# Pairwise field interactions: the first two halves made by turns, chunk by chunk, with another table of adds

## What was changed

The chunks of the first two halves are made in the order: first half `c` 0, second half `c` 0, first half `c` 1, second half `c` 1; from the third half on the order is as before. The second x tile comes in two pieces of 256 KB, like the first, and the transfers at the start are put in the order of use, with the second half's weights ahead of the second tile's first piece. Between the first two chunks and the next two stand 16 matmuls on zeros (two calls of `unread`), written into `rps`, which the first sum later starts anew. The table `PLAN` is another one: 47 chunks go to GpSimd in place of 42, 69 adds are by GpSimd in place of 76, 51 by DMA in place of 46, and 4 halves are unadded in place of 2 (the first, second, fifth and last, where it was the second and last). All engines step through the same new order.

```diff
@@ -86,25 +86,31 @@
 
 QUARTERS = [(0, 0), (0, 1), (1, 0), (1, 1)]
-CHUNKS = [(m, h, c) for m in range(NH) for h, c in QUARTERS]
-
-def chunks_before(m):
-    return 4 * m
-
-PLAN = ("guGgdGdGdGgGggdgDgdGgddGggDgDggdGdDDGggDggDgDgGdggDggDdGgGggdG"
-        "gdgDgdgGdgDgdGgdgDggDggDGgdgDgDgddGgdGgggDgDDGdggDgdGdGdgggggu")
+
+FIRST_CHUNKS = [(m, h, c) for c in range(2) for m in range(2) for h in range(2)]
+CHUNKS = FIRST_CHUNKS + [(m, h, c) for m in range(2, NH) for h, c in QUARTERS]
+
+def made_by(m):
+
+    return 6 if m == 0 else 4 * m + 4
+
+def chunks_of(m):
+    return [(i, h, c) for i, (n, h, c) in enumerate(CHUNKS) if n == m]
+
+PLAN = ("uuGGuDDGggdGGgdGdgdDgdgDGdGdgdGdgDdGGgdgDgggDgdGdgdGDggdGgDggg"
+        "GdgDgdGdGgdDgDgGddGGdGdgdGddGgDGddGGdGdGdGddGgDgGddGdggDgggggu")
 DMA_ADDS = {m for m in range(NH) if PLAN[m] in "dD"}
 UNADDED = {m for m in range(NH) if PLAN[m] in "uU"}
 
 def by_gpsimd(m, h, c):
-
-    return (h, c) == ((0, 0) if m else (0, 1)) and PLAN[m].isupper()
+    return (h, c) == (0, 0) and PLAN[m].isupper()
 
 def gpsimd_before(i):
...
@@ -152,11 +158,11 @@
 def transfers_in_order():
 
     out = []
-    for m in range(1, NH):
+    for m in range(2, NH):
         out.append((m - WLEAD, m, ("weights", m)))
     for k in range(XT):
         for b in range(2):
-            if (k, b) == (0, 0):
+            if k < 2 and b == 0:
                 continue
             users = halves_with_tile(k, b)
             free = max(halves_with_tile(k, 0)) + 1 if b else 0
...
@@ -276,13 +282,17 @@
                     wait_for_products(halves_with_multiplier(i - MBUF)[-1])
                 sp.dma_start(mult[:, i % MBUF], xm[g, :, :, b * HB:(b + 1) * HB]).then_inc(mult_loaded[i % MBUF], 16)
 
-            load_weights(0)
-
-            for h, c in QUARTERS:
+
+            for c in range(2):
                 part = slice(c * CH, c * CH + CH)
-                if h == 0:
-                    sp.dma_start(xs[:, 0, part], x[0, :, part]).then_inc(first_x_loaded[c], 16)
-                sp.dma_start(mult[:, 0, h, part], xm[HALVES[0][0][0], :, h, part]).then_inc(first_mult_loaded[h][c], 16)
+                for k in range(2):
+                    if c == 0:
+                        load_weights(k)
+                    sp.dma_start(xs[:, k, part], x[k, :, part]).then_inc(first_x_loaded[k][c], 16)
+                    if k == 0:
+                        for h in range(2):
+                            sp.dma_start(mult[:, 0, h, part],
+                                         xm[HALVES[0][0][0], :, h, part]).then_inc(first_mult_loaded[h][c], 16)
             for what in transfers_in_order():
                 if what[0] == "weights":
                     load_weights(what[1])
...
@@ -394,29 +404,30 @@
                 else:
                     pe.wait_ge(added, gpsimd_adds_before(m + 1))
 
-            def half(m):
+            def make_chunk(i):
+                m, h, c = CHUNKS[i]
                 job, b = HALVES[m]
                 slot = m % WBUF
-                pe.wait_ge(weights_loaded[slot], 16 * (m // WBUF + 1))
-                for k in sorted(tiles_of(job)):
-                    if (k, b) not in seen:
-                        seen.add((k, b))
-                        wait_for_x(pe, k, b)
-                for i, (h, c) in enumerate(QUARTERS, chunks_before(m)):
-                    if m == 0 and h == 0:
-                        pe.wait_ge(first_x_loaded[c], 16)
-                    if i >= TBUF:
-
-                        if by_gpsimd(*CHUNKS[i - TBUF]):
-                            pe.wait_ge(taken, gpsimd_before(i - TBUF + 1))
-                        else:
-                            pe.wait_ge(prod_ready, dve_before(i - TBUF + 1))
-                    if (h, c) == (1, 0) and m >= P1BUF and m - P1BUF not in UNADDED:
-
-                        wait_for_add(m - P1BUF)
-                    last = chunk(job, slot, h, c, i % TBUF)
-                    last.then_inc(t_ready, 1)
+                if (h, c) == (0, 0):
+                    pe.wait_ge(weights_loaded[slot], 16 * (m // WBUF + 1))
+                    for k in sorted(tiles_of(job)):
+                        if (k, b) not in seen:
+                            seen.add((k, b))
+                            wait_for_x(pe, k, b)
+                if m < 2 and h == 0:
+                    pe.wait_ge(first_x_loaded[m][c], 16)
+                if i >= TBUF:
+
+                    if by_gpsimd(*CHUNKS[i - TBUF]):
+                        pe.wait_ge(taken, gpsimd_before(i - TBUF + 1))
+                    else:
+                        pe.wait_ge(prod_ready, dve_before(i - TBUF + 1))
+                if (h, c) == (1, 0) and m >= P1BUF and m - P1BUF not in UNADDED:
+
+                    wait_for_add(m - P1BUF)
+                last = chunk(job, slot, h, c, i % TBUF)
+                last.then_inc(t_ready, 1)
 
             def sum_half(m):
                 group, place = place_of(m)
...
@@ -444,21 +455,29 @@
                                                     start=first and n == 1, stop=end and n == len(summed_products))
                 last.then_inc(half_summed, 1)
-
-            pe.wait_ge(zeros_ready, 1)
-            for _ in range(2):
+            def unread(banks):
+
                 for row in range(2):
                     for q in range(4):
                         rows = slice(E * row, E * row + E)
-                        nc.tensor.matmul(tps[32 * q:32 * q + 32, TBUF - 1, row, :], zeros[rows, 0:32], zeros[rows, :],
+                        nc.tensor.matmul(banks[32 * q:32 * q + 32, row, :], zeros[rows, 0:32], zeros[rows, :],
                                          start=True, stop=True)
+
+            pe.wait_ge(zeros_ready, 1)
+            unread(tps[:, TBUF - 1])
+            unread(tps[:, TBUF - 1])
             pe.wait_ge(ones_ready, 4)
 
-            seen = {(0, 0)}
+            seen = {(0, 0), (1, 0)}
             summed = 0
-            for m in range(NH):
-                half(m)
+            for i, (m, h, c) in enumerate(CHUNKS):
+                if (m, h, c) == (1, 0, 0):
+                    unread(rps)
+                    unread(rps)
+                make_chunk(i)
+                if i + 1 < made_by(m):
+                    continue
                 while summed < m and summed + lag_of(summed) <= m:
                     sum_half(summed)
                     summed += 1
...
@@ -470,19 +489,19 @@
         def _(dve):
             nc.vector.memset(zeros, 0.0).then_inc(zeros_ready, 1)
             seen = {(HALVES[0][0][0], 0)}
-            for m, (job, b) in enumerate(HALVES):
+            for i, (m, h, c) in enumerate(CHUNKS):
+                job, b = HALVES[m]
                 if (job[0], b) not in seen:
                     seen.add((job[0], b))
                     wait_for_multiplier(dve, m)
-                for i, (h, c) in enumerate(QUARTERS, chunks_before(m)):
-                    if by_gpsimd(m, h, c):
-                        continue
-                    if m == 0:
-                        dve.wait_ge(first_mult_loaded[h][c], 16)
-                    dve.wait_ge(t_ready, i + 1)
-                    into = prod1[:, m % P1BUF, c] if h else prod0[:, m % P0BUF, c]
-                    nc.vector.tensor_tensor(into, tps[:, i % TBUF], multiplier(m, h, c),
-                                            ALU.mult).then_inc(prod_ready, 1)
+                if by_gpsimd(m, h, c):
+                    continue
+                if m == 0:
+                    dve.wait_ge(first_mult_loaded[h][c], 16)
+                dve.wait_ge(t_ready, i + 1)
+                into = prod1[:, m % P1BUF, c] if h else prod0[:, m % P0BUF, c]
+                nc.vector.tensor_tensor(into, tps[:, i % TBUF], multiplier(m, h, c),
+                                        ALU.mult).then_inc(prod_ready, 1)
 
             dve.wait_ge(half_summed, NH)
             dve.wait_ge(sums_stored[1], 16 * (GROUPS_OF_SUMS - 1))
```

More of the change, by code:

```diff
@@ L217, in build @@
         mult_loaded = [sem(f"multipliers_{s}_loaded") for s in range(MBUF)]
-        first_x_loaded = [sem(f"first_x_chunk_{c}_loaded") for c in range(2)]
+        first_x_loaded = [[sem(f"first_x_{k}_chunk_{c}_loaded") for c in range(2)] for k in range(2)]
         first_mult_loaded = [[sem(f"first_multipliers_{h}_chunk_{c}_loaded") for c in range(2)] for h in range(2)]
@@ L238, in wait_for_x @@
         def wait_for_x(engine, k, b):
-            if (k, b) != (0, 0):
-                engine.wait_ge(x_loaded[k], 16 * (b + (k > 0)))
+            if k > 1 or b:
+                engine.wait_ge(x_loaded[k], 16 * (b + (k > 1)))
         def wait_for_multiplier(engine, m):
@@ L253, in wait_for_products @@
             def wait_for_products(m):
-                end = chunks_before(m + 1)
+                end = made_by(m)
                 sp.wait_ge(prod_ready, dve_before(end))
@@ L262, in load_weights @@
                 if m >= WBUF:
-                    sp.wait_ge(t_ready, chunks_before(m - WBUF + 1))
```

(11 more changed lines are left out.)

## The program it belongs to

```python
row, col = np.triu_indices(32, k=1)
p = x[:, row]
q = x[:, col]
out = jnp.einsum('bni,oni,bno->bn', p, kernel, q)   # (2048, 496), float32
```

## The kernel as it stood

| | |
|---|---|
| median of three runs | 564.25 us |
| the profiled execution: its time, its span | 564.26 us, 562.5 us |
| TensorE matmul (PE) busy | 552.7 us (98%), x9984 |
| VectorE (DVE) busy | 521.4 us (93%), x456 |
| GpSimd (POOL) busy | 488.8 us (87%), x173 |
| ScalarE (ACT) busy | 52.1 us (9%), x58 |
| PE `tps` / PE `rps` as shares of the chain that ended last | 76% / 19% |
| PE waiting for the DMA of an x tile | 3.2 us, once |
| adds by GpSimd, 128x2048 | x76, 4.592 us each |
| adds by DMA, 1024 KB | x46, 9.1 us from issue to landing |

### One profiled run, no edit

How to read it: one execution, slowest core, us unless ns; L and a number is a source line. 1 busy time by engine, 2 the same in 40 slices (tenths; PEclk the granted TensorE clock), 3 DMA queues, 4 the chain that set the end, 5 groups by cost and what they waited for, 6 DMA issues and landing times.

```text
span 562.5 us, 21228 instructions
## 1 busy us (share of the span) xinstructions
PE 552.7 (98%) x9984; PEld 198.4 (35%) x9984; DVE 521.4 (93%) x456; ACT 52.1 (9%) x58; POOL 488.8 (87%) x173
## 2 busy tenths in 40 slices
PE   6999999999999999999999999999999999999996
PEld 1322233333455433333333333353333333333332
DVE  3899999999999999999999999999999999999985
ACT  0001001000021000110001000011000101002000
POOL 1699999699989999999999799699996999899794
PEclk9999999999999999999999999999999999999999
DMA  8997258665899976879998569565779745979921
GB/s 270 405 319 159 58 151 179 143 142 121 183 204 245 316 167 144 264 192 233 321 279 199 124 140 220 113 152 124 177 163 205 172 125 113 195 175 235 224 52 40
DMA packets 36568, 104.67 MB, mean 186 GB/s; under 512 B 3840, under 2 KB 19712, under 8 KB 30592
## 3 DMA queue, kind: packets, MB, share of 16 engines
q0 software_dynamic: 6624, 48.24, 43.8%
q1 hardware_dynamic: 29712, 54.80, 29.9%
q10 hardware_dynamic: 144, 0.26, 0.1%
HBM read 50.86 MB, written 4.19 MB: 98 GB/s over the span
## 4 chain that ended last, share of the span: by engine, by line
PE 94%; DMA 1%; DVE 1%; POOLq 1%; POOL 1%; SPq 1%; issue 0%; DVEq 0%
PE tps L384 76%; PE rps L441 19%; DMA xs<-x_t 1%; DVE prod L484 1%; POOLq L195 1%; POOL prod L370 1%; SPq L285 0%; SPq L284 0%; SPq L265 0%; DVE sums L489 0%; DVEq L482 0%
## 5 line engine op out<-in xcount | busy, mean ns | idle before, releaser
L484 DVE TENSOR_TENSOR prod<-tps,mult 128x1024 f32<-128x1024 f32 x454 | 520.3, 1215 | 34.5 <-PE tps L384 33.1
L384 PE MATMUL tps<-xs,weights 64*32 64x512 f32 x7936 | 468.8, 592 | 3.6 <-DMA xs<-x_t 3.2
L370 POOL TENSOR_TENSOR prod<-prod 128x2048 f32<-128x2048 f32 x76 | 348.1, 4592 | 39.8 <-DVE prod L484 37.5
L384 PEld LDWEIGHTS tps<-xs,weights 64*32 64x32 f32 x7936 | 154.8, 106 | 291.0 <-DVE prod L484 147.6
L441 PE MATMUL rps<-prod,ones_quad 64*32 64x512 f32 x2016 | 136.9, 589 | 0.8 <-POOL prod L370 0.8
L356 POOL TENSOR_TENSOR prod<-prod,mult 128x1024 f32<-128x1024 f32 x42 | 105.8, 2520 | 3.5 <-ACT prod L326 3.5
L326 ACT ACTIVATE prod<-tps 128x1024 f32<-128x1024 f32 x42 | 43.1, 1027 | 405.9 <-PE tps L384 405.9
L441 PEld LDWEIGHTS rps<-prod,ones_quad 64*32 64x32 f32 x2016 | 43.4, 107 | 65.5 <-issue 60.8
L368 POOL DMA_DIRECT2D prod<-prod x46 | 40.3, 876 | 22.9 <-DVE prod L484 19.8
L315 ACT ACTIVATE sums<-rps 128x512 f32<-128x512 f32 x15 | 8.2, 596 | 100.5 <-PE rps L441 100.5
L453 PE MATMUL tps<-prod 64*32 64x512 f32 x32 | 3.7, 1056 | 1.5 <-DVE prod L471 1.5
## 6 DMA issues: line engine op xcount, KB each, us to landing
prod<-prod POOLq DMA_DIRECT2D x46, 1024.0 KB, 9.1
xs<-x_t SPq DMA_DIRECT2D x33, 512.0 KB, 9.7
weights<-w_t SPq DMA_DIRECT2D x124, 128.0 KB, 6.1
mult<-x_multipliers SPq DMA_DIRECT2D x15, 1024.0 KB, 9.2
sums_t<-sums SPq DMA_DIRECT2D x15, 256.0 KB, 4.2
mult<-x_multipliers SPq DMA_DIRECT2D x4, 256.0 KB, 6.7
xs<-x_t SPq DMA_DIRECT2D x2, 256.0 KB, 4.0
sums_t<-sums ACTq DMA_DIRECT2D x1, 256.0 KB, 2.6
```

The lines of the kernel that those rows point to most:

```text
L370: nc.gpsimd.tensor_tensor(total, total, other, ALU.add).then_inc(added, 1)
L384: last = nc.tensor.matmul(tps[32 * q:32 * q + 32, buf, row, :], weights[E * row:E * row + E, slot, at:at + 32], x_part(row, tile_of(row, f ...
L484: nc.vector.tensor_tensor(into, tps[:, i % TBUF], multiplier(m, h, c), ALU.mult).then_inc(prod_ready, 1)
```

## Timing with the edit

Change in run time: +0.39%.

The changed kernel takes 565.89 us, the median of 22 runs (562.42 to 570.84), beside 563.85 us for the kernel before (22 runs, 562.36 to 566.34). The ratio is 1.0039, with a 95% interval of 1.0022 to 1.0056: it is slower by 0.4%, where 561.6 us was forecast. The lowest times are the same, and it is the upper end that moved, by 4.5 us. The profiled execution took 563.14 us, 2.75 us less than the median, so its trace has the gain at the start in full and only a part of the loss.

A forecast was written before the change was run, and what follows sets the result against it. TensorE was taken to bound the kernel nearly everywhere. Gains of 1.3 us at the start and 1.4 us from the table, together 2.7 us, took 564.25 us to 561.6 us, range 558.6 to 565.0 us.

The forecast's parts named there:

- the unread matmuls fill the wait and keep the clock up: At the start, 16 unread matmuls of 1.7 us would fill TensorE's 3.17 us wait for the second x tile.
- the eighth chunk ends near 14.7 us instead of 17.76 us: At the start, filling the wait would let the first eight chunks end earlier, a gain of 3 us.
- 1.3 us remain at the start: At the start, the 3 us gain less two extra sums of 0.86 us, 1.7 us, leaves 1.3 us.
- one to two of 4 us of small stalls: From 22 to 102 us, taking 5.8 us of work off VectorE would win back one to two us.
- a gain of 1.4 us: The new table's term in the sum, for fewer small stalls behind VectorE from 22 to 102 us.
- The strongest way to the other side: Clock falls for eight chunks at the start, DMA adds cost 1.5 us of stalls: 567.5 us; any slowdown had chance 0.10.

## Afterwards

### Why the prediction was wrong

**The main cause.** The change is slower because its new table of adds and chunks costs more than its new start gains. With the new start and the old table the kernel took 562.17 us, 2.1 us under the kernel before. With the old start and the new table it took 569.32 us, 5.1 us over it. Together they are 565.89 us against 563.85 us, 2.0 us over it. That fits: 5.1 less 2.1 is 3.0 us, in which the extra sum of the first half, 0.86 us, is counted twice.

**What it is in the table.** Two more halves whose products are not added cost two sums of 0.86 us, an estimate from the trace. The rest, 3.4 us, goes when adds by DMA are taken out: with seven of the 51 given back to GpSimd, and nothing else changed, the kernel took 563.14 us instead of 566.49 us. Their number alone does not set it, for five more of them spread over the old table cost 1.5 us at most. They are also more crowded than before: of 120 stretches of five halves, 39 have three or more of them, where 21 had. Crowding goes with the time in five of six tables and is not shown to be the cause. The sixth, with the old table's adds and the new one's chunks, took 565.93 us, 3.8 us more than with the old chunks, at the old number and crowding; so how the chunks stand to the adds matters too. And 12 copies of 1024 KB that no engine waits for cost 4.3 us when GpSimd issues them, on the queue of the adds (566.43 us), but 0.9 us when SyncE does, on the queue of the loads (563.05 us), each over the same kernel without them (562.17 us).

**How it reaches TensorE.** Traces show three ways, all of them a transfer that lands late. The first is TensorE's own instructions. Two executions of the changed kernel, of 561.3 and 564.0 us span, differ between 142 and 222 us by 57 matmuls, 3.1 us, and the largest piece of it is a halt of 2.26 us inside a chunk, where the kernel has no wait. It ends 1.25 us after a 16 KB packet of the instruction queue has landed, and that packet started when the data of an add by DMA had just run out. Such halts, small ones with them, add up to 4.9 us over the usual gaps in the slower execution and 2.4 us in the quicker one, which is nearly all of the 2.7 us between them; with the new start and the old table they are 1.0 us. Of 57 in all traces 56 stand at the same place in every run of 256 of TensorE's instructions, and a trace has one such packet for about every 256 of them. The second is a late load of multipliers, 15.4 us from issue to landing, for which VectorE waited 2.77 us in the kernel with the new adds and the old chunks. The third is a late add itself, for which TensorE stood idle for 1.20 us in the kernel with the old adds and the new chunks. That the changed kernel needs its many adds by DMA to lose is shown by the seven given back. The copies point at the queue of the adds, but do not settle it: GpSimd spends 0.55 us on issuing each, the adds behind them start later, and 3.3 of the 5.0 us that their trace lies behind came after the last copy had landed. That late instructions carry most of the loss in every execution is not shown either: of most kernels there is one trace, often of a quicker execution. Halts of 1 us and more inside a chunk or a sum are one to three in those of the changed kernel and none in that of the kernel before. With seven adds given back there is none, yet the small ones still add up to 1.9 us.

The Trainium skill, Runtime: NRT & Kernel Launch, section Instruction fetch mechanics, says that the sequencer brings its instructions in blocks of 16 KiB, 256 each, by a DMA queue of its own, and that the cost of crossing a block is mostly hidden. The blocks are there in the trace (79 packets, 1.29 MB, for 20,096 weight loads and matmuls), the late gaps come back at one place in every 256 instructions, and the halt of 2.26 us is where the cost was not hidden. The Trainium skill, DMA: Bandwidth & Descriptors, section Queues, rings and completion order, says that each DMA engine takes turns between the queues it has work for, a packet at a time. That fits a small transfer that falls behind a crowd of large ones; no run here separates it from other ways.

**Step by step.**

- That the unread matmuls fill the wait and keep the clock up: right. They take 1.72 us, and the 64 matmuls behind them take 3.43 us at a granted clock of 1.00, where 64 took 5.36 us before, behind a wait of 3.17 us, and the granted clock was 0.53 from 12.4 to 16 us.
- That the eighth chunk ends near 14.7 us instead of 17.76 us: right, it ends at 14.92 us, 0.2 us later than forecast.
- That 1.3 us remain at the start once two extra sums are paid: about right. The start with one extra sum gained 2.1 us, so with the second, an estimate, it would be 1.2 us.
- That the new table, by taking 5.8 us of work off VectorE, brings back one to two of 4 us of small stalls between 22 and 102 us, read as stalls behind VectorE: this is the step that failed. VectorE's busy time did fall, from 521.4 to 516.3 us, but from 22 to 102 us TensorE took 1423 matmuls where it had taken 1419, which is 0.2 us. With seven adds by DMA given back, and VectorE as light, the kernel took 563.14 us, where the old table with one more sum would take 563.0 us, an estimate (562.17 plus 0.86): the lighter VectorE was worth nothing. What the table took from VectorE it paid for in five more adds by DMA, and that price was put at nothing in the sum. The table's balance beside its two sums was forecast as a gain of 1.4 us and came out as a loss of 3.4 us (5.1 less 1.7).
- The strongest way to the other side, in which late pieces let the clock fall and five more adds hold TensorE at the product buffers, 567.5 us: half right. The clock stayed up. The adds by DMA were the trouble, but as far as the traces show through what lands late, mostly not as waits at the product buffers. The range ended at 565.0 us, 0.9 us short, since this way was given too little weight.

### What to carry to other kernels

Read a change that moves work from an engine to the DMA as a change for everything else that comes by DMA, the engines' instructions included, and price it before you count the gain. In a long unrolled kernel that keeps TensorE 98% busy, a halt inside a group of matmuls with no releaser is worth a look at the instruction queue, and at the number of instructions between one such halt and the next: here it was a multiple of 256. When two edits come as one, each alone against the same base is the first experiment to make: here they were 2.1 us down and 5.1 us up.

### What had not been expected of the hardware

- TensorE, with 79 instruction packets in 560 us, one every 7 us, can be held up by one that is late: 2.26 us inside a chunk. After such a packet lands it takes another 1.25 to 1.55 us to go on, in the halts of 1.0 us and more.
- In eleven traces none of 836 instruction packets was used sooner than 1.2 us after it had landed.
- Twelve HBM copies of 1024 KB cost 4.3 us through the queue on which GpSimd issues and 0.9 us through the queue on which SyncE issues, with the copied bytes the same. How, is open.
- The new table and start together widen the spread and leave the best run where it was: 562.42 to 570.84 us against 562.36 to 566.34 us before.
